# VectorE and ScalarE make the normalised adjacency and the mask behind the steps of the second and third recurrent pass

### What does this kernel compute?

```python
h = relu(layernorm(x)); x = x + lstm_gcn(h, adj)       # layer 1, passes p = 1..4 at its end
h = relu(layernorm(x))                                 # layer 2
e = leaky_relu(s1[:, :, None] + s2[:, None, :], 0.2)
e = where(adj == 0, -inf, e)                           # the mask
x = x + softmax(e) @ Wh
h = relu(layernorm(x))                                 # layer 3
A_norm = adj + eye(n)
deg = A_norm.sum(0) + A_norm.sum(1) - diagonal(A_norm)
A_hat = A_norm * rsqrt(deg)[:, None] * rsqrt(deg)[None, :]
agg = einsum('nm,bmd->bnd', A_hat, h)                  # then two linear layers with batch norms
```

### Which lines change?

The preparation of the normalised adjacency is taken from the start of the attention layer. Each chunk is made in five parts on VectorE: the sum of the high and low transposed part into a float32 work tile, the identity added on its diagonal block, the scaling on both sides, the mask of the same chunk of `A`, and the low part; ScalarE copies the high part beside the fourth. `hat_slot` numbers the 20 places: one part follows `h_low` in every step of the first and the last repeat of passes 2 and 3. The transposes on TensorE and the buffer `Th` are gone; layer 3 waits for `hat_ready`.

```diff
--- before.py
+++ after.py
@@ -198,8 +198,7 @@
         dinv_all = deg_t
-        loops = carve(SF, 5120, CH, P)
-        Th = carve(SF, 3072, CH, T)
+        hat = (deg_rows, carve(SF, 9216, T))
         gcn_w32 = carve(SF, 2048, 2, P)
@@ -328,7 +327,8 @@
         gcn_hh = sem("gcn_h_hi")
-        ahat_tmp = sem("ahat_tmp")
+        hat_sum, hat_loop, hat_scaled = sem("hat_sum"), sem("hat_loop"), sem("hat_scaled")
+        hat_hi, hat_ready = sem("hat_hi"), sem("hat_ready")
 
@@ -402,6 +402,13 @@
 
+        def hat_slot(p, r, s, k):
+
+            if p not in (2, 3) or not isinstance(r, int):
+                return None
+            at = 0 if p == 2 else 8
+            return divmod(at + (2 * p if r else 0) + 2 * s + k, 5)
+
         def begun(p, r):
@@ -411,10 +418,9 @@
                   ("colsum", 0), ("diag", 0), ("deg", 0), ("tw", 0), ("dinv", 0), ("bnw", 0), ("fold", 0),
-                  ("wih", 0), ("wih", 1), ("wih", 2), ("wih", 3), ("whh", 0), ("whh", 1), ("whh", 2),
-                  ("ahat", 0), ("ahat", 1), ("ahat", 2), ("ahat", 3)]
-        BANKS = [3, 4, 5, 6, 7, 7, 7] + [7] * 7 + [0, 1, 2, 3] + [1, 5, 7] + [4, 5, 6, 7]
-        BEFORE_GCN, INPUT_WEIGHTS, STATE_WEIGHTS, A_HAT = range(0, 4), range(14, 18), range(18, 21), range(21, 25)
+                  ("wih", 0), ("wih", 1), ("wih", 2), ("wih", 3), ("whh", 0), ("whh", 1), ("whh", 2)]
+        BANKS = [3, 4, 5, 6, 7, 7, 7] + [7] * 7 + [0, 1, 2, 3] + [1, 5, 7]
+        BEFORE_GCN, INPUT_WEIGHTS, STATE_WEIGHTS = range(0, 4), range(14, 18), range(18, 21)
 
@@ -488,7 +494,7 @@
                     b = st.b(0)
-                    if isinstance(b, int) and b == 1:
+                    if isinstance(b, int) and b == 3:
                         pool.wait_ge(h_split, SUB[SKIP + 1])
@@ -530,7 +536,7 @@
                     bk = bank[BANKS[g]]
-                    if 4 <= g < INPUT_WEIGHTS[0] or g in A_HAT:
+                    if 4 <= g < INPUT_WEIGHTS[0]:
                         pe.wait_ge(prep_done, g if BANKS[g - 1] == BANKS[g] else g - c)
@@ -571,10 +577,6 @@
                         mm = transposes4(BANKS[g], [dinv_cols[:, c * P:(c + 1) * P] for c in range(CH)])
-                    elif kind == "ahat":
-                        pe.wait_ge(diag_ready, 2)
-                        mm = transposes4(BANKS[g], [loops[:, c, :] if t == c else A[:, t, c * P:(c + 1) * P]
-                                                    for t in range(CH)])
                     elif kind == "wih":
@@ -742,6 +744,8 @@
                     b, r = st.b(2), st.ring(2, 2)
+                    if isinstance(st.j, int) and st.j == 2:
+                        pe.wait_ge(hat_ready, CH)
                     pe.wait_ge(l2_split, b + 1)
@@ -759,8 +763,6 @@
             def gat_between(j):
-                if j == 0:
-                    prepare(A_HAT)
                 if j == NB + 2:
@@ -848,9 +850,6 @@
                         i = act.activation(WHh[:, c, :], bk, ACT.Copy, scale=0.5)
-                    elif kind == "ahat":
-                        act.wait_ge(ahat_tmp, c + 1)
-                        i = act.activation(Ath[:, c, :], Th[:, c, :], ACT.Copy)
                     else:
@@ -909,6 +908,12 @@
 
+            def hat_high(slot):
+                if slot and slot[1] == 3:
+                    c = slot[0]
+                    act.wait_ge(hat_scaled, c + 1)
+                    act.activation(Ath[:, c, :], hat[c % 2], ACT.Copy).then_inc(hat_hi, 1)
+
             def lstm_pair(p, r, following):
@@ -918,6 +923,7 @@
                             tanh_c(p, r, s, k)
+                            hat_high(hat_slot(p, r, s, k))
                         elif k == 1:
@@ -1141,10 +1145,6 @@
                         i = dve.tensor_copy(dinv_all, bk)
-                    elif kind == "ahat":
-                        dve.scalar_tensor_tensor(out=Th[:, c, :], in0=bk, scalar=dinv[:, c:c + 1], in1=dinv_all,
-                                                 op0=ALU.mult, op1=ALU.mult).then_inc(ahat_tmp, 1)
-                        continue
                     elif kind == "wih":
@@ -1262,6 +1262,29 @@
 
+            def hat_part(slot):
+                if not slot:
+                    return
+                c, part = slot
+                w, wd = hat[c % 2], hat[c % 2][:, c * P:(c + 1) * P]
+                if part == 0:
+                    if c >= 2:
+                        dve.wait_ge(hat_ready, c - 1)
+                    dve.tensor_tensor(w, Ath[:, c, :].bitcast(F32), Atl[:, c, :].bitcast(F32),
+                                      ALU.add).then_inc(hat_sum, 1)
+                elif part == 1:
+                    dve.wait_ge(hat_sum, c + 1)
+                    dve.tensor_tensor(wd, wd, ident[:, :], ALU.add).then_inc(hat_loop, 1)
+                elif part == 2:
+                    dve.wait_ge(hat_loop, c + 1)
+                    dve.scalar_tensor_tensor(out=w, in0=w, scalar=dinv[:, c:c + 1], in1=dinv_all, op0=ALU.mult,
+                                             op1=ALU.mult).then_inc(hat_scaled, 1)
+                elif part == 3:
+                    dve.tensor_scalar(A[:, c, :], A[:, c, :], 0.0, NEG, ALU.is_equal, ALU.mult).then_inc(mask_ready, 1)
+                else:
+                    dve.wait_ge(hat_hi, c + 1)
+                    dve.tensor_tensor(Atl[:, c, :], w, Ath[:, c, :].bitcast(F32), ALU.subtract).then_inc(hat_ready, 1)
+
             def lstm_pair(p, r, following):
@@ -1273,6 +1296,7 @@
                             h_low(p, r, s, k)
+                            hat_part(hat_slot(p, r, s, k))
                         elif k == 1:
@@ -1381,9 +1405,6 @@
             dve.wait_ge(h_split, SUB[SKIP + 1])
-            for c in range(CH):
-                i = dve.tensor_tensor(loops[:, c, :], A[:, c, c * P:(c + 1) * P], ident[:, :], ALU.add)
-            i.then_inc(diag_ready, 1)
 
@@ -1413,17 +1434,8 @@
             def gat_between(j):
-                if j == 0:
-
-                    prepare(A_HAT)
                 if j == 1:
-                    for g in A_HAT:
-                        c = GROUPS[g][1]
-                        split_lo(Atl[:, c, :], Th[:, c, :], Ath[:, c, :]).then_inc(prep_done, 1)
-
-                    dve.tensor_scalar(A[:, :, :], A[:, :, :], 0.0, NEG, ALU.is_equal,
-                                      ALU.mult).then_inc(mask_ready, 1)
-                    dve.wait_ge(mask_ready, 1)
+                    dve.wait_ge(mask_ready, CH)
                 for k in L2_EARLY.get(j, ()):
```

### Where does the old version spend its time?

One profiled execution on the slowest core, in us unless ns is written; L12 is line 12 of the kernel. 1 busy time (PEld: TensorE's weight loads), 2 busy tenths in 40 slices (PEclk: granted clock), 3 DMA queues, 4 the chain that ended last, 5 costly groups with the idle time before them and its releaser, 6 DMA issues.

```text
span 898.4 us, 14212 instructions
## 1 busy us (share of the span) xinstructions
PE 784.8 (87%) x3852; PEld 608.2 (68%) x3852; DVE 667.1 (74%) x1822; ACT 593.3 (66%) x1225; POOL 239.9 (27%) x737
## 2 busy tenths in 40 slices
PE   3988999989999999999579999989887876999986
PEld 2777888767779988777346666657665324777774
DVE  4676886698877778676779999985776564787873
ACT  4343554797767766565379999985665655877773
POOL 4343440000000000010645454415663004323220
PEclk9898999999999999999669999999999886999999
DMA  8400000000000000000000000001000000011101
GB/s 239 114 1 0 0 0 1 1 0 1 0 1 1 1 0 1 1 1 0 0 2 1 1 1 0 0 1 47 1 0 1 0 0 0 24 31 30 35 23 48
DMA packets 21453, 13.73 MB, mean 15 GB/s; under 512 B 750, under 2 KB 19867, under 8 KB 21403
## 3 DMA queue, kind: packets, MB, share of 16 engines
q1 hardware_dynamic: 21402, 13.13, 5.2%
HBM read 8.94 MB, written 4.19 MB: 15 GB/s over the span
## 4 chain that ended last, share of the span: by engine, by line
PE 56%; DVE 14%; issue 11%; ACT 11%; POOL 5%; DVEq 1%; DMA 1%; ACTq 0%; POOLq 0%; SPq 0%
PE bank L309 12%; PE bank L311 11%; PE bank L310 11%; PE bank L691 9%; PE bank L526 6%; PE bank L697 3%; ACT scratch_f L900 3%; DVE scratch_f L1247 2%; ACT scratch_f L302 2%; POOL ln_root L288 1%; ACT scratch_f L909 1%; ACT scratch_f L1056 1%; PE bank L734 1%; DVE z_kept L1459 1%; DVE ln_stats L265 1%
## 5 line engine op out<-in xcount | busy, mean ns | idle before, releaser
L900 ACT ACTIVATE scratch_f<-bank,lstm_bias 128x512 f32<-128x512 f32 (+1 forms) x252 | 147.0, 639 | 22.0 <-PE bank L311 16.2
L526 PE MATMUL bank<-ident,scratch_f 128*128 128x128 f32 x720 | 108.8, 289 | 47.2 <-ACT scratch_f L1056 16.2
L302 ACT ACTIVATE scratch_f<-x_stream,ln_bias,ln_rstd 128x128 f32 (+1 forms) x256 | 105.0, 482 | 47.7 <-POOL ln_bias L294 47.7
L526 PEld LDWEIGHTS bank<-ident,scratch_f 128*128 128x128 f32 x720 | 85.6, 147 | 70.9 <-issue 26.4
L496 POOL TENSOR_TENSOR scratch_f<-col_hi,col_lo 128x512 f32 (+1 forms) x16 | 34.8, 2174 | 320.9 <-DVE col_lo L1263 293.3
L691 PE MATMUL bank<-scratch_f 128*128 128x512 f32 (+3 forms) x256 | 95.0, 514 | 3.8 <-DVE scratch_f L1296 3.8
L309 PE MATMUL bank<-col_hi,scratch_r 128*128 (+2 forms) x252 | 93.6, 371 | 5.2 <-ACT scratch_f L900 3.5
L309 PE MATMUL bank<-scratch_r 128*128 128x512 f32 (+4 forms) x224 | 84.7, 378 | 12.0 <-DVE state_lo L1263 8.6
L309 PE MATMUL bank<-adjT_hi,scratch_r 128*128 128x512 f32 x192 | 80.3, 418 | 14.8 <-DVE scratch_r L1401 8.3
L310 PE MATMUL bank<-col_lo,scratch_r 128*128 (+2 forms) x252 | 92.8, 368 | 0.0
L311 PE MATMUL bank<-col_hi,scratch_r 128*128 (+2 forms) x252 | 92.5, 367 | 0.0
(11 more groups left out here) (187 smaller groups left out, 1830.9 us busy)
## 6 DMA issues: line engine op xcount, KB each, us to landing
x_stream<-in_x SPq DMA_DIRECT2D x16, 256.0 KB, 5.4
out_x<-x_stream SPq DMA_DIRECT2D x16, 256.0 KB, 2.3
adj_rows<-in_adj SPq DMA_DIRECT2D x2, 1024.0 KB, 5.6
scratch_f<-in_L_gnn_Whh SPq DMA_DIRECT2D x1, 768.0 KB, 9.6
scratch_f<-in_L_gnn_W SPq DMA_DIRECT2D x2, 128.0 KB, 2.2
scratch_f<-in_L_gnn_Wqkv SPq DMA_DIRECT2D x1, 192.0 KB, 2.5
scratch_f<-in_L_gnn_Wg SPq DMA_DIRECT2D x2, 64.0 KB, 5.4
gat_w<-in_L_gnn_W SPq DMA_DIRECT2D x1, 64.0 KB, 1.8
```

Of the source, the lines that this page charges most:

```text
L302: i = act.activation(N[:, st.ring(lag, ring), c, :], X[:, bass.ds(b, 1), c, :].rearrange("p o d -> p (o d)"), ACT.Relu, bias=nbias[:, r, c ...
L526: mm = pe.transpose(bank[bk][:, i * P:(i + 1) * P], s, ident[:, :])
L900: i = act.activation(tile_view(TG[:, k, g, :], p), tile_view(bank[4 * k + g], p), ACT.Tanh, bias=lstm_bias[:, p - 1, g:g + 1], scale=1.0 i ...
```

### What were the times without the change?

| | before |
|---|---|
| time, median of 3 runs | 900.56 us |
| the profiled execution | 900.09 us, span 898.4 us |
| TensorE (PE) busy | 784.8 us (87%) |
| VectorE (DVE) busy | 667.1 us (74%) |
| ScalarE (ACT) busy | 593.3 us (66%) |
| GpSimd (POOL) busy | 239.9 us (27%) |
| second pass begins, third ends | about 212 us, about 352 us |
| last recurrent step ends, attention begins | 430.6 us |

### What was expected?

VectorE's serial chain was taken to set the end of each repeat of recurrent pass 3 and nearly that of pass 2. 900.6 + 7 (inserted parts) - 4 (hand-over) = 903.6 us, range 899.6 to 907.6 us.

### Did it help?

The edit cost 0.61% of the run time.

The changed kernel took 906.82 us (median of 4 runs, 905.41 to 907.63) against 900.87 us of the kernel before beside it; the ratio is 1.0061, interval 1.0042 to 1.0081, so it is 5.5 us slower (3.8 to 7.3).

A forecast was written before the change was run, and what follows sets the result against it.

The forecast's parts named there:

- parts in a chain with little slack: Recurrent passes 2 and 3: 20 instructions join VectorE's serial chain, which has under 1 us to spare; cost about 7 us.
- The size of that term: Passes 2 and 3: 9.3 us of inserted VectorE instructions, some 1.5 us taken up by pass 2's waits; about 7 us.
- ScalarE's copies fit into its idle time: Recurrent passes: ScalarE's four copies of the high part were claimed to fit its idle time; no cost was counted.
- The hand-over gives 4 us: Start of the attention layer: with the preparation gone, normalisations come some 2 and 4 us sooner; 4 us taken off.
- The low clock "should merely move with it": Behind the recurrent passes: TensorE's low-clock stretch was to shift with the earlier work; no gain or loss counted.
- The sum: Whole kernel: 900.6 us plus 7 us in the passes less 4 us at the hand-over, 903.6 us; slower at 0.66.

The follow-up runs named there:

- the first four experiments: Changed kernel with parts ahead of the state value (ratio 0.9999), hand-over alone (0.9985), TensorE's transposes kept (1.0040), or without ScalarE's copies (1.0043).

### Why was the prediction right, and where its parts were off?

**The main cause: parts in a chain with little slack. Right.** The prediction held that VectorE's serial chain sets the end of each repeat of recurrent pass 3 and nearly that of pass 2, so that the 20 instructions ("parts") that the change puts behind the low part of the state cost most of their own length. Measured, passes 2 and 3 grew by 5.65 us, for 9.6 us of parts. The same parts added to the kernel before, with nothing else changed, made these passes 5.4 us longer and the kernel 6.1 us slower (interval 4.1 to 8.1 us). Moved three instructions ahead, into the 0.62 to 0.77 us in which VectorE waits for ScalarE's tanh, they cost 1.8 us, and the kernel took as long as before (ratio 0.9999, interval 0.9974 to 1.0023). The place is the cause, not the work; that the kernel as a whole took as long as before owes something to the emptier hand-over, but the 3.9 us between the two places stand in the passes themselves.

**The size of that term: 7 us predicted, 5.65 us measured.** The prediction counted 9.3 us of parts, 3.7 us of them in pass 2 with 1.5 us taken up there, and 5.6 us in pass 3 with almost nothing taken up; these terms make 7.8 us, which it called about 7. Start to start a chunk's parts took 0.60 + 0.20 + 0.66 + 0.34 + 0.60 = 2.4 us, so 9.6 us for four; what was mis-sized is the part that is taken up. Pass 2 took up 2.4 us of 3.9 us, and pass 3 grew by only 4.2 us of 5.7 us: its last repeat, with six parts of 3.0 us, grew by 1.9 us. And 0.3 us of the 4.2 us are not the chain's: ahead of the first repeat's matmuls TensorE waited 2.65 us for the low part, its clock was then at 1.2 GHz from 280.0 to 283.4 us, and the repeat took 20.96 us, where three kernels with the same parts and no fall of the clock there took 20.7 us. In a further one such a fall, behind a wait of 2.37 us, cost 1.5 us. Longer waits of TensorE are a second price of the parts, which the prediction did not have.

**ScalarE's copies fit into its idle time. Right within 0.4 us.** With the copies left out the two passes were 0.4 us shorter, nearly all of it in the last repeat of pass 3.

**The hand-over gives 4 us. Right as far as the term went.** The prediction took 4 us off for the preparation that is gone from the start of the attention layer. The first copy of `s1`, VectorE's first instruction for a batch of that layer's scores, came 12.3 us behind the last recurrent step instead of 15.8 us, the second 19.9 us instead of 23.9 us: 4.0 us.

**The low clock "should merely move with it". Wrong; this step failed.** The prediction let the stretch at 1.2 GHz behind the recurrent passes move with the work. The clock came back to 2.4 GHz at 474.5 us instead of 465.6 us, 9 us later, where the work was 2.5 us later; between the second and the fifth copy of `s1` the kernel lost 2.6 us of the 4.0 us again. With the hand-over emptied and no parts in the passes at all, the gain likewise shrank from 4.1 us to 2.0 us at the fifth copy, and the kernel was only 1.4 us faster than before (interval: 3.9 us faster to 1.1 us slower). That rules the passes out as the reason. Putting TensorE's 16 transposes of the adjacency back did not bring the clock back sooner (36.8 us behind the last step), but they ran ahead of the last step's end there, not 3.0 to 7.5 us behind it as before the change, where the clock rose behind them from 438.3 to 441.7 us. What speaks against the missing transposes as the reason is the kernel in which only GpSimd's second column sum waits for the last step again: it has none either, and its clock was back 31.6 us behind that step. What is left is the timing of the layer's first matmuls: in the kernel before, the first dense stretch of them (from 463.6 us) got the clock back; in the changed one that stretch, from 466.1 us, brought no return, and the clock rose only in the one from 470.6 us. The Trainium skill says, in "TensorE: Matmul & The Clock Gate", section "What's actually happening", that the monitor behind the clock runs free of the kernel, so that the moment of return depends on where the work falls; the profiles do not contradict it, and none of them can show it. All five profiles with the emptied hand-over and GpSimd's early sum had the clock back 36.3 to 37.4 us behind the last step, both with the old hand-over 34.9 and 35.0 us, and the one with GpSimd's sum late 31.6 us; but each kernel has only one profile. How much of the 2.6 us belongs to the change and how much to chance stays open.

**Not in the prediction: GpSimd's earlier sum.** The change also lets GpSimd's second and third column sum of the attention layer start ahead of the last recurrent step's end (`b == 3` for `b == 1`). The second did; it ran from 432.85 to 435.40 us, and VectorE's last state value beside it took 1.75 us instead of 0.69 us, on the path. With that one number put back it took 0.69 us, at the price of 0.46 us at the first copy of `s1`: 0.6 us net. The Trainium skill, "SBUF — State Buffer", section "SBUF: two separate sides", says that VectorE and GpSimd share a pair of ports under an exclusive lock, and that a VectorE instruction with two inputs in SBUF, coming later than a GpSimd instruction that reads SBUF, waits for the whole of it. The trace agrees: the state value has two such inputs, and it ended at 435.95 us, 0.55 us behind the end of GpSimd's sum, though it had started at 434.20 us.

**The sum.** In the profiled executions: -0.2 us up to pass 2, +5.65 us in passes 2 and 3, +1.07 us in pass 4 (1.10 us less 0.03 us), -4.0 us at the hand-over, +2.6 us by the clock, +0.1 us behind it: 5.2 us, the difference of the spans. Predicted were 7 - 4 = 3 us; the 5.5 us of the ratio lie in the range of -1 to +7 us that it gave. Two unforeseen terms of 1.07 and 2.6 us against one that was 1.35 us too large make up the 2.2 us, within 0.1 us, by which the profiles went over it. The direction rests on a mechanism that held; that the time lies inside the range owes something to errors of opposite sign.

### What carries over to other kernels?

"Idle 25% of the time" says nothing of an engine in a recurrence; ask at which instruction it waits, and put extra work directly ahead of that wait. An instruction that stands behind the chain's result and ahead of its next link costs up to its full length (here 5.65 us of 9.6 us) and leaves the wait as it was, while the same instruction ahead of the wait is free up to the wait's length. A stage emptied of its preparation gives what the chain of its first results shows, less what the engines newly side by side cost each other, and a gain measured where TensorE's clock is low must be followed to where it has come back.

### What did the runs show of the hardware?

A wait of TensorE of 2 us may or may not bring its clock down. In pass 4 GpSimd's first column sum runs beside VectorE's rounding of the state, in the kernel before and in all others; there the rounding takes 2.25 us instead of 0.43 us, and TensorE waits 1.99 us. The timeline of the kernel before:

```profile
390.94 2.52 POOL L496 TENSOR_TENSOR scratch_f<-col_hi,col_lo 128x512 f32<-128x512 f32 x1 [256.09 <-DVE col_lo L1263]
391.50 2.25 DVE L1258 CAST scratch_r<-scratch_f 128x512 fp32r<-128x512 f32 x1
393.79 0.69 DVE L1263 TENSOR_TENSOR state_lo<-scratch_f,scratch_r 128x512 fp32r<-128x512 f32 x1
...
394.53 0.50 PE L309 MATMUL bank<-scratch_r 128*128 128x512 f32 x1 [1.99 <-DVE state_lo L1263]
```

In the profiles of the kernel before, the changed one, the one with the transposes and the one without ScalarE's copies the clock stayed at 1.00 behind it. With the parts added to the kernel before it fell (windows of that kernel, columns as above):

```profile
397.00:401.00 4.00, 2.12 (x9) 1.35 (x8) 3.93 (x5) 1.13 (x2) 2.52 (x1) 1.00 0.00 0
401.00:405.00 4.00, 3.89 (x11) 3.07 (x12) 2.47 (x5) 2.25 (x4) 0.00 (x0) 0.63 0.00 0
405.00:409.00 4.00, 4.00 (x18) 3.18 (x17) 2.80 (x5) 1.65 (x3) 0.00 (x0) 0.95 0.00 0
```

So it did with the parts ahead of the state value (0.59), with the hand-over alone (0.70) and with GpSimd waiting again (0.62), in the same place. The matmuls there follow each other at 0.43 us instead of 0.23 us, and the repeat is 1.6 us longer: 37.75 us for 36.15 us. At the head of pass 3, where the parts make TensorE wait 2.65 to 2.69 us (1.56 us in the kernel before), it fell in two of five profiles. A lower clock goes with the spread of the kernel before: of its 31 runs beside the first four experiments the 14 with a mean granted clock of 0.957 or more took 899.3 to 901.1 us, and the 17 with 0.953 or less 902.3 to 907.0 us. The kernel with the hand-over alone took 896.6 and 898.7 us in its two runs at 0.957, and 899.1 to 903.1 us in its eight at 0.953 or less; grouped so, after the fact, it gains more than the 1.4 us of all runs together. Differences of this size are as large as what was to be measured; the table of repeats told the two apart where the median could not.
